# One-hots for looked-up batches in a graph network's first layer: comparing two tensors instead of a tensor and a scalar

### What does this kernel compute?

```python
h = jnp.maximum(_layernorm(x, axis=-1), 0.0)
msg = jnp.concatenate([h[src], edge_attr_32], axis=1)
agg = jax.ops.segment_sum(msg, dst, num_segments=6250)
x = x + jax.nn.relu(jnp.concatenate([h, agg], axis=1) @ W.T + b)
```

### What was edited?

Lookup one-hots on VectorE were a compare of the batch's source numbers (int16, 512 per partition, the same in every partition) with one float32 number per partition. They become a compare of two int16 tensors: the source numbers, seen as 256 pairs, and a pair that holds the partition's node number twice, repeated 256 times by its access pattern. GpSimd fills the new tensor of pairs once, in the head of the kernel, with two copies, and three waits for the constants count two more.

```diff
+        node_pairs = sb("node_pairs", [P, HOTS_DVE, 2], I16)
...
             @block.tensor
             def _(pe):
-                pe.wait_ge(s_const, 10)
+                pe.wait_ge(s_const, 12)
...
                 pool.wait_ge(s_const, 8)
+                for t in range(2):
+                    pool.tensor_copy(node_pairs[:, :, t], node_at[:, :]).then_inc(s_const, 1)
...
-                pool.wait_ge(s_const, 10)
+                pool.wait_ge(s_const, 12)
...
-                dve.wait_ge(s_const, 10)
+                dve.wait_ge(s_const, 12)
...
                             for n in hots_dve(b):
                                 if n >= 4 or not b.early(LOOK_EVERY):
                                     dve.wait_ge(s_used_dve, before + n - 3)
-                                dve.tensor_scalar(dve_hots[:, n % 4, :], look_in(b),
-                                                  node_at[:, n:n + 1], None, ALU.is_equal)\
-                                   .then_inc(s_hot_dve, 1)
+                                wide = [P, BATCH // 2, 2]
+                                dve.tensor_tensor(
+                                    dve_hots[:, n % 4, :].rearrange("p (e t) -> p e t", t=2),
+                                    look_in(b).rearrange("p (e t) -> p e t", t=2),
+                                    node_pairs[:, n:n + 1, :].to_broadcast(wide),
+                                    ALU.is_equal).then_inc(s_hot_dve, 1)
```

### What does the profiler show before the change?

How to read it: one execution, slowest core, us unless ns; L and a number is a source line. 1 busy time by engine, 2 the same in 40 slices (tenths; PEclk the granted TensorE clock), 3 DMA queues, 4 the chain that set the end, 5 groups by cost and what they waited for, 6 DMA issues and landing times. The chain is left out here.

```text
span 6922.4 us, 163476 instructions
## 1 busy us (share of the span) xinstructions
PE 4874.3 (70%) x37998; PEld 3557.0 (51%) x38194; DVE 4690.2 (68%) x22440; ACT 4196.0 (61%) x11640; POOL 5165.9 (75%) x5709
## 2 busy tenths in 40 slices
PE   4777777777776666666666659998677777777774
PEld 4666666666663332233323238886555555555553
DVE  6555565655547666666666679998666666666667
ACT  4566665665634555555555559996566666666664
POOL 6777777777757777777777759995677777777774
PEclk8899999998977666766666669999777777777776
DMA  4333333333326666666666648886333333333221
GB/s 131 97 106 107 106 108 97 116 98 105 104 80 163 169 170 168 170 170 170 170 170 170 169 145 269 268 267 231 120 80 79 79 80 79 79 80 79 79 79 48
DMA packets 672886, 909.41 MB, mean 131 GB/s; under 512 B 141174, under 2 KB 429928, under 8 KB 672441
## 3 DMA queue, kind: packets, MB, share of 16 engines
q1 hardware_dynamic: 502366, 605.50, 28.1%
q0 software_dynamic: 168944, 301.30, 18.2%
q10 hardware_dynamic: 1357, 0.47, 0.0%
HBM read 696.57 MB, written 210.28 MB: 131 GB/s over the span
## 5 line engine op out<-in xcount | busy, mean ns | idle before, releaser
L775 POOL DMA_INDIRECT rows<-src_rows,idx_slots x1563 | 1495.4, 957 | 534.2 <-issue 475.2
L775 POOL DMA_INDIRECT rows<-rel_rows,idx_slots x1563 | 1481.1, 948 | 511.3 <-issue 449.8
L775 POOL DMA_INDIRECT rows<-node_rows,idx_slots x1371 | 1529.4, 1116 | 439.0 <-issue 411.1
L1354 PE MATMUL bank<-onehot,ones 128*128 128x512 f32 x1568 | 1253.1, 894 | 129.2 <-ACT onehot L1363 121.3
L1067 ACT ACTIVATE dst_pairs<-pre,minus_node 128x512 bf16<-128x512 int16 x816 | 583.6, 721 | 753.1 <-PE bank L1095 748.9
L1363 ACT ACTIVATE onehot<-ident,fresh_slots 128x128 f32<-128x128 f32 x3136 | 989.1, 386 | 35.2 <-DVE fresh_slots L1490 33.6
L1095 PE MATMUL bank<-by_chunk,dst_pairs 128*128 128x192 bf16 x6144 | 719.9, 267 | 322.8 <-DVE dst_pairs L1166 322.8
L1451 PE MATMUL bank<-w_e,edge_in 128*128 128x256 f32 x784 | 396.8, 601 | 737.5 <-DVE onehots L855 736.3
L1434 ACT ACTIVATE onehot<-onehots,exp_bias 128x512 bf16<-128x512 f32 x392 | 283.0, 722 | 936.3 <-DVE max_by_chunk L1532 901.1
L1451 PEld LDWEIGHTS bank<-w_e,edge_in 128*128 128x128 f32 x784 | 164.4, 260 | 1248.2 <-DVE onehots L855 828.4
L1095 PEld LDWEIGHTS bank<-by_chunk,dst_pairs 128*128 128x128 bf16 x6144 | 555.2, 106 | 420.0 <-DVE dst_pairs L1166 408.6
(11 more groups left out here) (302 smaller groups left out, 11919.3 us busy)
## 6 DMA issues: line engine op xcount, KB each, us to landing
edge_in<-dst_line SPq DMA_DIRECT2D x392, 256.0 KB
spill<-rows SPq DMA_DIRECT2D x392, 256.0 KB
rows<-spill SPq DMA_DIRECT2D x392, 256.0 KB, 3.2
hot_rows<-rows SPq DMA_DIRECT2D x98, 712.0 KB
onehots<-hot_rows SPq DMA_DIRECT2D x196, 356.0 KB, 3.5
onehots<-src_low SPq DMA_DIRECT2D x98, 512.0 KB
edge_in<-in_ea_l SPq DMA_DIRECT2D x98, 256.0 KB
edge_in<-in_eaT_l SPq DMA_DIRECT2D x392, 64.0 KB
```

Source lines behind the costliest of these rows:

```text
L775: pool.indirect_dma_start(out=to[:, b.slot(ROW_RING), g, :], out_offset=None, in_=table, in_offset=bass.IndirectOffsetOnAxis(ap=idx_slots[ ...
L1354: return pe.matmul(bank, ones[:, :], diag[:, b.slot(2), :, :].rearrange("p g e -> p (g e)"), start=start, stop=True)
```

### How long did it take before?

| | |
|---|---|
| median of 3 runs | 6919.91 us (6874.67 to 6929.36) |
| profiled execution, its time | 6924.26 us |
| its span | 6922.4 us |
| layer 0's lookup one-hots on VectorE run | from 82.6 to 1982.6 us |
| in 60 to 2000 us: busy | TensorE 1376.32, VectorE 1122.20, ScalarE 1166.62, GpSimd 1523.99 us |
| in 60 to 2000 us: granted clock of TensorE | 0.89 |
| layer 0's gathers, in the whole span | 1371, 1529.4 us busy, mean 1116 ns |

### Did it help?

The edit cost 6.7% of the run time.

The kernel became slower: 7377.96 us (median of 10 runs, 7365.64 to 7390.79) against 6919.86 us (10 runs), a ratio of 1.0667 with a 95% interval of 1.0647 to 1.0688.

The account below looks back on a forecast made before the run. The prediction took layer 0's pass to be bound by GpSimd's gathers. From 6920 us it subtracted 103 to 156 us of stalls, with dearer compares mostly hidden, for about 6790 us, range 6715 to 6885.

Parts of the forecast that it names:

- what bounds the pass: Layer 0's pass: GpSimd's gathers bound it, 1071 of them busy 1175.7 us of 1500, only 4.6 us waiting for another engine.
- the gain: Layer 0's gathers: stalls fall by 103 us if proportional to VectorE's run length, 156 us if to its square.
- 214 us of stalls: Layer 0's gathers: 0.158 us above an undisturbed 0.94 us, times 1071, is 169 us; 214 us scaled to the 1900 us pass.
- if a compare of two tensors lets the gather through: Lookup compares on VectorE: condition for the change to take the first part out of the run that stalls gathers.
- the stretch that it rested on: Layer 0's timeline: gather begun at 701.88 took 2.50 us, ending 0.11 us after a tensor-and-scalar compare run from 702.09 to 704.27.
- the rule on two SBUF inputs: VectorE against GpSimd: two SBUF inputs of tensor_tensor contend with GpSimd's reads; noted as not yet shown by any run.
- GpSimd's second port pair: SBUF access during the lookup compares: tensor_tensor was said to have no mode that takes this pair.
- the other case: Layer 0's pass: stalls stay and dearer compares lengthen each batch's path through TensorE, giving 7018 us; slower 0.06.
- dearer compares: Lookup compares on VectorE: 420 ns against 356, 98 us more over 1536, expected mostly hidden off the gathers' path.

### Why was the prediction wrong?

**The main cause.** With both inputs of the lookup compare in SBUF, a gather that begins during the compares is mostly held near its start until VectorE's unbroken run of instructions ends. Of the 384 gathers that began there 95% took over 1.1 us (22% of 278 before), their mean was 2.62 us in place of 1.23, and the total of all gathers rose by 437.5 us, which is the span's 437.0 us. Shown by changing only the place of one input: with the node numbers in PSUM the kernel took 6925.2 us, with the same numbers, type and compare time in SBUF 7766.83 us.

**Right: what bounds the pass.** The prediction took layer 0's pass to be bound by GpSimd's gathers. They run end to end, before and after, and in every run the span moved as their total did: by -8.4 us as the gathers fell by 8.1 us with the node numbers in PSUM, by 842.6 as they rose by 839.7 with the same float32 numbers in SBUF, by 124.4 and 126.6 with a fifth tensor-and-scalar compare, by 186.1 and 185.9 with a short sum behind the new compares.

**Not borne out: the gain.** The prediction expected 103 to 156 us from taking the lookup compares out of the run of tensor-and-scalar instructions that holds a gather near its end, out of 214 us of stalls (240.7 us by count over all gathers). Time above 0.94 us in gathers that ended about 0.1 us after that run did fall, from 167.7 to 46.6 us, by 121 us. That this lies in the range confirms nothing, since most gathers that began during the new compares were held before they came to that point (317 of 365 over 1.1 us were held near their start). With the node numbers in PSUM the new compares did let gathers through (16% of 764 over 1.1 us), and there was no gain either: time above 0.94 us was 232.5 us against 240.7, and the kernel took 6925.2 us. The holding moved to gathers that began during the target one-hots (150 of 218 over 1.1 us, 7 of 212 before). That run's compares are longer than those of the change (675 against 414 ns), so what compares of 414 ns that let gathers through would give stays open.

**Wrong: "if a compare of two tensors lets the gather through".** This condition carried the whole forecast and was not tested against the trace; it failed for 95% of the 384 gathers that began during the new compares. The prediction worked with the one way of being held, near the end. The other, near the start, was in the trace of the kernel before, some microseconds behind the stretch that it rested on. The timeline there:

```profile
713.41 1.13 DVE L1166 TENSOR_SCALAR dst_pairs<-pre,node_at 128x512 bf16<-128x512 int16 x4
713.70 2.98 POOL L775 DMA_INDIRECT rows<-node_rows,idx_slots  x1 [0.30 <-issue]
...
714.45 0.87 DVE L1127 TENSOR_SCALAR onehots<-iota,dst_rel 128x128 f32<-128x128 f32 x4
...
715.24 0.35 DVE L1146 TENSOR_SCALAR rows<-onehots,lane 128x512 bf16<-128x512 bf16 x1
...
715.50 0.36 DVE L1152 TENSOR_TENSOR rows<-iota_b,src_high 128x200 bf16<-128x200 bf16 x1
```

This gather ended at 716.68, 0.82 us after the last instruction of the run, which is the high one-hot: a compare of two tensors in SBUF, present before the change. It was held to the end of that one, near its start. Such gathers cost only 36.4 us of the pass before. One instruction per batch step was of this kind, and the change made it five, but that this alone made such holds frequent is not shown: all 44 such gathers before the change began during tensor-and-scalar instructions ahead of the high one-hot, as this one did.

In the Trainium skill, "SBUF — State Buffer", section "Who interferes with whom", an instruction of VectorE with two SBUF inputs contends with an instruction of GpSimd that reads SBUF. The trace agrees, with 95% of 384 gathers over 1.1 us. The same section reports a probe in which tensor_tensor did not stall a DMA, and infers the reason: it takes only the read side of the port pair, while writing a DMA's descriptors needs the write side. For this gather the measurement decides otherwise: 7766.83 us with both inputs of the compare in SBUF, 6925.2 us with one of them in PSUM. The prediction named the rule on two SBUF inputs and gave it neither a price nor a chance. What it calls GpSimd's second port pair is, by that section, VectorE's second and the only one of GpSimd.

**Wrong: the side and mechanism of the other case.** A slower kernel was set at 7018 us, through dearer compares on each batch's path to TensorE, with a chance of 0.06 for slower by over 1%. The compares did cost 90 us more (98 forecast), but off the path: with the node numbers in PSUM they cost 947.0 us in place of 454.5, and the time stayed where it was before the change.

**How much the longer run alone explains.** In the kernel before, a fifth tensor-and-scalar compare per batch step, which makes the group about as long as the four new compares (1.39 against 1.42 us), cost 126.6 us of gathers, against 437.5 us for the change: a longer group has a price, and it is not the main one. A much longer group (2.47 us) with the node numbers in PSUM cost none. Where gathers are held near their start, though, the run's length sets what a hold costs: one short sum behind the four new compares, which breaks the run, gave 267 us back (7110.5 us).

### What carries over to other kernels?

Where GpSimd's gathers bound a stage, read VectorE's instructions as a price on them: note for held gathers how long after the end of which instruction they end, and look for more than one such distance before moving work from one kind of instruction to another. An operand in PSUM in place of SBUF, even in a dearer instruction, can be the cheaper one for the engine that bounds (6925.2 against 7766.83 us here). If such operands must stay in SBUF, a break in the run can be worth more than its own time: here a sum of 0.27 us per batch step gave 267 us back over the kernel.

### What did the runs show of the hardware?

- A gather has two places at which VectorE can hold it: near its start (it then ends 0.79 to 0.85 us after the run that held it) and near its end (0.08 to 0.17 us after). In the changed kernel the first carries 594.8 us, the second 46.6 us. That the first is the reading of its indices from SBUF is an inference; no run varied where the indices lie.
- A held gather does not get in between two instructions of the run, also where the later ones are of the other kind: it waited through tensor-and-scalar compares behind the compares of two tensors (2.44 us from 1014.96 to 1017.40). With a sum with one SBUF input behind the compares, 214 of 329 held gathers ended 0.81 to 0.93 us after the compares, so they got in there.
- Left open: how often a tensor-and-scalar compare holds a gather near its start. Of the gathers that began during the target one-hots 3% of 212 took over 1.1 us in the kernel before, but 69% of 218 (121.8 us above 0.94 us) with the node numbers in PSUM, where the gathers meet that group at other points of their course. No run tells what decides it.
